# Expert tiles as pairs of 256 rows: gate and up weights become the stationary operand, copied per half expert, and the first tile comes eight chunks later

## The edit

Rows of an expert are planned in pairs of tiles (256 rows): 8192/256 + 7 = 39 pairs, so 78 steps in place of 71. A step is now one half (256) of an expert's 512 inner columns for all 256 rows of a pair. Its share of the split weights, 512 KB, is copied beforehand inside the on-chip memory to one of four buffers. Gate and up products have 128 weight columns stationary and the 256 rows moving, so that the hidden values come out turned; the four transposes and ScalarE's copy of them go. Down products of the two steps of a pair gather in one bank. The plan and the tiles start with group 2 instead of group 1, and the tiles enter at chunk 48 instead of 40. One stage is added between the split of a tile and its gate product. The diff, cut to its core:

```diff
+ROWS2 = 2 * P
-MOE_TILES = T * TOPK // P + E - 1
+PAIRS = T * TOPK // ROWS2 + E - 1
+MOE_TILES = 2 * PAIRS
-SLOTS = 8
+SLOTS = 4
+PLAN_FROM = 2
-LAST_FROM = SLOTS * (LAST - 1)
+LAST_PAIR = SLOTS * (LAST - PLAN_FROM)
+LAST_FROM = 2 * LAST_PAIR
-TILE_FROM = STEADY
+TILE_FROM = STEADY + CHUNKS
...
-        w_hi = sb("w_hi", [P, 2, NW], F32R)
-        w_lo = sb("w_lo", [P, 2, NW], F32R)
+        w_split = sb("w_split", [P, B, 2, 2, WP], F32R)
+        w_now = ring("w_now", [P, 2, 2, WP], F32R, n=NWN)          # NWN = 4
...
-            for q in range(TILE_FROM - 2, ALL):
+            for q in range(STEADY - 2, ALL):
...
-                i = tile(q, -2)
+                i = tile(q, 1)
+                if i is not None:
+                    half = sp.value_load(woff[0:1, i // 2:i // 2 + 1], min_val=0, max_val=(E - 1) * INTER)
+                    if i >= NWN:
+                        sp.wait_ge(sm["u_ps"], i - NWN + 1)
+                    sp.dma_start(w_now[i % NWN][:, :, :, :].rearrange("p l j n -> p (l j n)").bitcast(F32),
+                                 w_flat[:, bass.ds(half + i % 2 * WP, WP), :].rearrange("p n f -> p (n f)")
+                                 ).then_inc(wn_in[i % NWN], 16)
+                i = tile(q, -3)
...
-                mm(bank[:, :], t_hi[i2][:, :], w_hi[:, j, w], start=True, stop=False)
-                mm(bank[:, :], t_hi[i2][:, :], w_lo[:, j, w], start=False, stop=False)
-                return mm(bank[:, :], t_lo[i2][:, :], w_hi[:, j, w], start=False, stop=True)
+            def gate_up(j, bank, i):
+                w, hi, lo = w_now[i % NWN], t_hi[i // 2 % 2], t_lo[i // 2 % 2]
+                for c in range(2):
+                    to, cs = bank[:, c * ROWS2:(c + 1) * ROWS2], slice(c * P, (c + 1) * P)
+                    mm(to, w[:, 0, j, cs], hi[:, :], start=True, stop=False)
+                    mm(to, w[:, 1, j, cs], hi[:, :], start=False, stop=False)
+                    last = mm(to, w[:, 0, j, cs], lo[:, :], start=False, stop=True)
+                return last
...
-                i = tile(q, 3)
+                i = tile(q, 4)
...
+                    if i % 2 == 0:
+                        pe.wait_ge(sm["tlo_done"], i + 2)
+                    pe.wait_ge(wn_in[i % NWN], turn(i, NWN))
...
-                    for c in range(NC):
-                        last = nc.tensor.transpose(ps_h(i)[:, c * P:(c + 1) * P],
-                                                   hid[i % 2][:, c * P:(c + 1) * P], ident)
-                    last.then_inc(sm["hT_ps"], 1)
...
-                    for c in range(NC):
-                        last = mm(ps_y, hidT[i % 2][:, c * P:(c + 1) * P],
-                                  wd[:, bass.ds(w + c * P, P)], start=(c == 0), stop=(c == NC - 1))
+                    if i % 2 == 0 and i >= 2:
+                        pe.wait_ge(sm["ysb_done"], i - 2 if i >= FREE + 4 else i)
+                    for t in range(2):
+                        for c in range(2):
+                            last = mm(ps_y(i)[:, t, :], hid[i % 2][:, c * ROWS2 + t * P:c * ROWS2 + (t + 1) * P],
+                                      wd[:, bass.ds(w + (i % 2 * 2 + c) * P, P)],
+                                      start=(i % 2 == 0 and c == 0 and t == 0), stop=(i % 2 == 1 and c == 1 and t == 1))
...
-                    A(hidT[i % 2][:, :], ps_h(i)[:, :], ACT.Copy).then_inc(sm["hT_sb"], 1)
```

More of the change, by code:

```diff
@@ L24 @@
 ROW = D + 4
-REGION = T + P
+ROWS2 = 2 * P
+REGION = T + ROWS2
 PAD_ROW = E * REGION
-X_ROWS = PAD_ROW + P
+X_ROWS = PAD_ROW + ROWS2
 Y_ROWS = T * TOPK
-MOE_TILES = T * TOPK // P + E - 1
+PAIRS = T * TOPK // ROWS2 + E - 1
+MOE_TILES = 2 * PAIRS
 TOKEN_TILES = T // P
@@ L44 @@
 CHUNKS = 8
-SLOTS = 8
+SLOTS = 4
 LAST = GROUPS - 1
-LAST_FROM = SLOTS * (LAST - 1)
-LAST_SLOTS = MOE_TILES - LAST_FROM
+PLAN_FROM = 2
+LAST_PAIR = SLOTS * (LAST - PLAN_FROM)
+LAST_FROM = 2 * LAST_PAIR
+LAST_SLOTS = PAIRS - LAST_PAIR
 FILL = 5
 STEADY = CHUNKS * FILL
-TILE_FROM = STEADY
+TILE_FROM = STEADY + CHUNKS
 def plan_of(i):
-    return min(i // SLOTS + 1, LAST)
+    return min(i // (2 * SLOTS) + PLAN_FROM, LAST)
 X_LOADS = [(0, 2), (2, 4), (4, 8), (8, 12), (12, 16)]
@@ L77, in constants @@
     c[:, C_BASE:C_BASE + E] = np.arange(E) * REGION
-    c[:, C_SLOT:C_SLOT + LAST_SLOTS] = np.arange(LAST_SLOTS) * P
+    c[:, C_SLOT:C_SLOT + LAST_SLOTS] = np.arange(LAST_SLOTS) * ROWS2
     c[:, C_CUM:C_CUM + E * E] = np.tril(np.ones((E, E))).reshape(-1)
@@ L97 @@
 NWD = 8
+NWN = 4
 NXT = 3
@@ L195, in block_kernel @@
         ereg = sb("ereg", [1, LAST_SLOTS])
-        woff = sb("woff", [1, MOE_TILES], I32)
-        rowoff = sb("rowoff", [1, MOE_TILES], I32)
+        woff = sb("woff", [1, PAIRS], I32)
+        rowoff = sb("rowoff", [1, PAIRS], I32)
         fill_at = sb("fill_at", [1, E], I32)
-        fill = sb("fill", [P, ROW])
+        fill = sb("fill", [P, 2, ROW])
         NW = E * INTER
         WP = NW // B
-        w_hi = sb("w_hi", [P, 2, NW], F32R)
-        w_lo = sb("w_lo", [P, 2, NW], F32R)
+        w_split = sb("w_split", [P, B, 2, 2, WP], F32R)
+        w_flat = w_split[:, :, :, :, :].rearrange("p i l j n -> p (i l j n)").bitcast(F32).rearrange("p (n f) -> p n f", f=4)
+        w_now = ring("w_now", [P, 2, 2, WP], F32R, n=NWN)
         wd = sb("wd", [P, NW])
[L207 to L213, removed]
         th = ring("th", [P, INTER])
         hid = ring("hid", [P, INTER])
-        hidT = ring("hidT", [P, INTER])
+        w_raw = [wd[:, k * 2 * WP:(k + 1) * 2 * WP].rearrange("p (j n) -> p j n", j=2) for k in range(NWD)] + [
+            a[:, :].rearrange("p (j n) -> p j n", j=2) for a in th + hid]
+        xrow = ring("xrow", [P, ROW], n=XR)
+        tn, t32 = [b2_wide, minus_mean], [bv_wide, b1_wide]
+        t_hi = ring("t_hi", [P, ROWS2], F32R)
+        t_lo = ring("t_lo", [P, ROWS2], F32R)
         ysb = ring("ysb", [P, D], n=RING)
-        YB = NT * TOPK * D
-        yin = [w_lo[:, b * YB // NW, b * YB % NW:b * YB % NW + YB].bitcast(F32).rearrange(
+        yin = [w_split[:, b, 1, :, :].rearrange("p j n -> p (j n)").bitcast(F32).rearrange(
             "p (t k d) -> p t k d", t=NT, k=TOPK) for b in range(B)]
@@ L260, in block_kernel @@
         ps_u = lambda i: banks[2 + two(i)]
-        ps_h = lambda i: banks[4 + two(i)]
+        ps_y = lambda i: banks[4 + (1 if i >= FREE and i // 2 % 2 else 0)][:, 0:2 * D].rearrange("p (t d) -> p t d", t=2)
         ps_x = banks[6][:, 0:P]
-        ps_y = banks[6][:, P:2 * P]
         ps_z = lambda b: banks[b % 8][:, 0:NT * D].rearrange("p (t d) -> p t d", t=NT)
@@ L279, in block_kernel @@
                  "plan_step ends_done plan_done fill_ready fill_done dup_done cr_done whi_done wlo_done wlo2_done "
-                 "tn_done xr_ps t32_done thi_done tlo_done g_ps u_ps th_done ga_done hid_done hT_ps hT_sb y_ps ysb_done "
+                 "tn_done xr_ps t32_done thi_done tlo_done g_ps u_ps th_done ga_done hid_done y_ps ysb_done "
                  "yadd_done z_done st3_done mv3_done var3_done rs3_done shift3_done o_done").split()
@@ L287, in block_kernel @@
         xt_in, x_in = sems("xt_in", NXT), sems("x_in", len(X_LOADS))
-        w_in, sent = sems("w_in", NWR), sems("sent", GROUPS)
+        w_in, wn_in, sent = sems("w_in", NWR), sems("wn_in", NWN), sems("sent", GROUPS)
         xr_in, y_sent, y_in, o_sent = sems("xr_in", RING), sems("y_sent", RING), sems("y_in", YR), sem("o_sent")
@@ L309, in tile @@
             return i if 0 <= i < MOE_TILES else None
-        ALL = TILE_FROM + MOE_TILES + 7
+        ALL = TILE_FROM + MOE_TILES + 8
         @block.sync
@@ L355, in _ @@
             sp.wait_ge(sm["fill_ready"], 3)
-            sp.dma_start(expert_rows[PAD_ROW:PAD_ROW + P, :], fill[:, :]).then_inc(sm["fill_done"], 16)
+            two_of = lambda rows: rows.rearrange("(p two) d -> p two d", two=2)
+            sp.dma_start(two_of(expert_rows[PAD_ROW:PAD_ROW + ROWS2, :]), fill[:, :, :]).then_inc(sm["fill_done"], 16)
             load_xt(5)
             FILL_FROM = CHUNKS * LAST + 25
-            for q in range(TILE_FROM - 2, ALL):
+            for q in range(STEADY - 2, ALL):
                 g = at(q, -7)
@@ L370, in _ @@
                             sp.wait_ge(sm["ends_done"], 1)
-                        end = sp.value_load(fill_at[0:1, e:e + 1], min_val=0, max_val=X_ROWS - P)
-                        sp.dma_start(expert_rows[bass.ds(end, P), :], fill[:, :]).then_inc(sm["fill_done"], 16)
-                i = tile(q, -2)
+                        end = sp.value_load(fill_at[0:1, e:e + 1], min_val=0, max_val=X_ROWS - ROWS2)
+                        sp.dma_start(two_of(expert_rows[bass.ds(end, ROWS2), :]), fill[:, :, :]).then_inc(sm["fill_done"], 16)
+                i = tile(q, 1)
[7 more added lines that the diff above has]
+                i = tile(q, -3)
                 if i is not None:
                     k = plan_of(i)
-                    if i % SLOTS == 0 and i <= LAST_FROM:
-                        for g in range(k + 1) if k == 1 else (k,):
```

(83 more changed lines are left out.)

5 lines of the change are left out of this document (removed).

## The computation

```python
# x: (16, 256, 128) float32; H = 128, 8 experts, top 2, inner width 512
x = layernorm(x + attention(x))                  # one head of width 128
h = x + layer_norm(x, g1, b1) @ attn_w.T
t = layer_norm(h, g2, b2).reshape(4096, 128)
logits = t @ gate_w.T                            # (4096, 8)
top_vals, top_idx = top_k(logits, 2); rw = softmax(top_vals)
for e in range(8):
    g = t @ gate_proj[e].T                       # (4096, 512)
    u = t @ up_proj[e].T
    out += comb[:, e:e+1] * ((silu(g) * u) @ down_proj[e].T)
return layernorm(h + out)
```

## Baseline

| | us |
|---|---|
| median of 3 runs | 357.41 (356.64 to 358.24) |
| the profiled execution's own time | 359.61 |
| its span | 357.8 |

### Profiler output for the unedited kernel

One profiled execution on the slowest core, in us unless ns is written; L12 is line 12 of the kernel. 1 busy time (PEld: TensorE's weight loads), 2 busy tenths in 40 slices (PEclk: granted clock), 3 DMA queues, 4 the chain that ended last, 5 costly groups with the idle time before them and its releaser, 6 DMA issues.

```text
span 357.8 us, 8603 instructions
## 1 busy us (share of the span) xinstructions
PE 313.7 (88%) x1988; PEld 269.6 (75%) x1988; DVE 256.4 (72%) x1041; ACT 238.3 (67%) x559; POOL 199.3 (56%) x239
## 2 busy tenths in 40 slices
PE   4877897848999989998999899899999999996870
PEld 3766786736888888887988788688888888874750
DVE  3498878888797869696977988766666766630670
ACT  2777755736866867677678678677777777750381
POOL 0182477856757646683787687686444443341470
PEclk9998998989999999999999999999999999999996
DMA  7980710125222121111212212332211111003951
GB/s 241 350 268 13 270 50 30 48 62 143 63 54 74 34 67 47 46 48 47 60 49 64 58 55 61 92 99 69 57 51 46 38 42 35 17 19 105 350 194 59
DMA packets 27871, 31.96 MB, mean 89 GB/s; under 512 B 4769, under 2 KB 21413, under 8 KB 27824
## 3 DMA queue, kind: packets, MB, share of 16 engines
q1 hardware_dynamic: 23504, 22.88, 21.4%
q0 software_dynamic: 4320, 8.53, 7.1%
HBM read 20.16 MB, written 11.68 MB: 89 GB/s over the span
## 4 chain that ended last, share of the span: by engine, by line
PE 59%; DVE 12%; issue 8%; ACT 6%; DMA 6%; POOL 6%; SPq 1%; POOLq 0%; ACTq 0%; DVEq 0%
PE bank L557 16%; PE bank L504 9%; PE bank L506 8%; PE bank L505 8%; PE bank L543 8%; POOL expert_rows L1383 3%; DMA w_lo<-moe_rows 2%; DVE hid L1225 2%; PE bank L567 2%; ACT xs L964 2%; PE bank L441 2%; PE bank L481 1%; ACT xs L765 1%; PE bank L457 1%; PE bank L448 1%
## 5 line engine op out<-in xcount | busy, mean ns | idle before, releaser
L1392 POOL DMA_INDIRECT moe_rows<-ysb,xrow x71 | 70.6, 994 | 84.5 <-ACT ysb L791 77.9
L557 PE MATMUL bank<-wd,hidT 128*128 x568 | 76.4, 277 | 3.6 <-ACT t L798 2.8
L1383 POOL DMA_INDIRECT expert_rows<-rows,place x64 | 63.1, 986 | 22.7 <-issue 13.5
L557 PEld LDWEIGHTS bank<-wd,hidT 128*128 128x128 f32 x568 | 69.0, 192 | 6.2 <-issue 5.9
L504 PE MATMUL bank<-w_hi,t_hi 128*128 x142 | 63.4, 446 | 5.3 <-DVE hid L1225 4.7
L506 PE MATMUL bank<-w_hi,t_lo 128*128 x142 | 56.7, 400 | 0.0
L505 PE MATMUL bank<-w_lo,t_hi 128*128 x142 | 56.3, 397 | 0.0
L804 ACT ACTIVATE th<-bank 128x512 f32<-128x512 f32 x71 | 42.6, 600 | 14.2 <-PE bank L506 13.9
L1225 DVE SCALAR_TENSOR_TENSOR hid<-th,bank 128x512 f32<-128x512 f32 x71 | 48.3, 680 | 3.8 <-ACT th L804 3.7
L1229 DVE TENSOR_TENSOR hid<-hid,bank 128x512 f32<-128x512 f32 x71 | 48.8, 687 | 2.5
L817 ACT ACTIVATE hidT<-bank 128x512 f32<-128x512 f32 x71 | 42.5, 599 | 10.9 <-PE bank L543 10.7
(11 more groups left out here) (163 smaller groups left out, 547.1 us busy)
## 6 DMA issues: line engine op xcount, KB each, us to landing
xrow<-expert_rows SPq DMA_DIRECT2D x71, 66.0 KB, 1.9
w_lo<-moe_rows SPq DMA_DIRECT2D x16, 256.0 KB, 4.8
wd<-weights SPq DMA_DIRECT2D x12, 256.0 KB, 5.9
xT<-xt SPq DMA_DIRECT2D x8, 256.0 KB, 4.8
wd<-weights SPq DMA_DIRECT2D x4, 512.0 KB, 5.3
out<-xs SPq DMA_DIRECT2D x16, 128.0 KB, 1.7
xs<-x SPq DMA_DIRECT2D x3, 512.0 KB, 5.2
moe_rows<-ysb,xrow POOLq DMA_INDIRECT x71, 2.3
```

The source lines that it names most:

```text
L557: last = mm(ps_y, hidT[i % 2][:, c * P:(c + 1) * P], wd[:, bass.ds(w + c * P, P)], start=(c == 0), stop=(c == NC - 1))
L1383: G.indirect_dma_start(out=expert_rows[:, :], out_offset=bass.IndirectOffsetOnAxis(ap=place[:, i, k:k + 1], axis=0), in_=rows[:, i, k, :], ...
L1392: G.indirect_dma_start(out=moe_rows[:, :], out_offset=bass.IndirectOffsetOnAxis(ap=xrow[i % XR][:, C_DST:C_DST + 1].bitcast(I32), axis=0), ...
```

## On the chip

Run time went up by 6.6%.

The changed kernel takes 381.87 us (median of 10 runs, 379.29 to 384.31), the kernel before 358.11 us beside it: ratio 1.066, 95% interval 1.062 to 1.070. It is 23.8 us slower. The profiled execution took 379.29 us, with a span of 377.4 us, 19.6 more than the span before.

The account below looks back on a forecast made before the run. The prediction took TensorE to set the pace wherever tiles run. It summed 3 us less work, 3 less stalls and 3 to 4 more idling to 355 us, with a range of 343 to 372.

Parts of the forecast that it names:

- TensorE sets the pace wherever tiles run: In the tile stretches: TensorE is the limit, busy all of 40 us with tiles alone and 38.6 of 40 beside attention.
- The copies fit: In each step's weight copy: 512 KB every 2.6 us, 200 GB/s, asked for three steps ahead, were expected to fit.
- Twelve pieces of 256 columns at 0.12 to 0.13 us, a step at 2.55: In gate and up products: twelve pieces instead of six, about 0.1 us more per step, making a step about 2.55 us.
- The padding eats what the transposes gave: Over all steps: 78 steps take 199 us of TensorE where 71 tiles took 202, despite 0.43 us of transposes removed each.
- Small stalls beside attention go, 3 us: In steps beside attention: ScalarE loses a copy, which should remove some small stalls, 3 us less.
- The later start is nearly paid back, 3 to 4 us stay: At the tiles' start: first gate product at about 90 instead of 79.0 us, nearly paid back, 3 to 4 us more idling.
- The range, 343 to 372 us: For the whole kernel: slow end about 372 us if weight loads or copies don't hide, steps at 2.8 us; slower 0.38.

## Afterwards

### Why the prediction was wrong

**The main cause of the slowdown is SyncE's instruction stream.** SyncE is the engine that issues the loads and copies, in order. The change gives it one more register load with its range check, and one more DMA issue per step, for the weight copy. In the changed kernel SyncE then needs 2.66 us per step, and TensorE, undisturbed, 2.45. With the offsets loaded once per pair instead of once per step and their range checks left out, and every byte still copied, the kernel took 366.2 us instead of 381.9, and TensorE was busy for 40.0 of 40 us after attention where it had been for 37.7. That is 15.6 of the 23.8 us lost (12.4 of 19.6 by the spans of the profiled executions). Most of the rest is the later start of the tiles: put alone on the kernel before, it cost 8 to 9 us.

**The steps of the argument, one by one:**

- *TensorE sets the pace wherever tiles run.* True of the kernel before in its late tiles, false of the changed one. This is the step that failed. I had taken TensorE's own time for the pace, and never priced SyncE, because it carries no busy time on the page of the profile, and in the kernel before it had time to spare: it waited for ScalarE's norms 69.0 us in all. A step of SyncE's took 2.66 us, 0.21 more than one of TensorE's.
- *The copies fit.* I compared bytes per second and found room, and there was room: with SyncE relieved, 262 GB/s ran beside a full TensorE. What I left out is that each copy also has to be issued, by an engine that works in order, and that its address comes from a register load. With 512 KB copies that load took 557 ns (median). With every instruction kept and the copies cut to 64 KB it took 270 ns, SyncE's step was 2.37 us, TensorE's late steps fell to 2.43, and the kernel took 368.6 us. So the traffic did cost time, by slowing the issuing engine and not by holding back the data.
- *Twelve pieces of 256 columns at 0.12 to 0.13 us, a step at 2.55.* Right in kind; they started every 0.12 us and the step was 2.45, a little better. (The terms as given, 2.85 less 0.43 and 0.1 more, come to 2.52.) The weight loads, about 190 ns each, stayed hidden behind the matmuls: they would not fit between starts 0.12 us apart. The Trainium skill's page "TensorE: Matmul & The Clock Gate" says, under "Step-by-step: what each phase is for", that weight loads can be pulled ahead of matmuls in flight; these starts agree.
- *The padding eats what the transposes gave.* Right. Leaving out four empty steps took the kernel with one load per pair from 366.2 to 357.8 us, so a step costs 2.1 to 2.4 us at the margin, and the seven added ones cost 15 to 17. The 0.40 us saved per step would be worth 17.6 us over the 44 steps that follow attention, about the same.
- *Small stalls beside attention go, 3 us.* No sign of it. From 120 to 160 us TensorE was busy for 37.4 of 40 us in the changed kernel, with SyncE relieved too, and for 38.6 in the kernel before. Beside attention the first 30 steps took 3.56 us each, and 3.79 in the kernel before with the tiles moved eight chunks later: 0.23 saved and not 0.40. What holds them is open.
- *The later start is nearly paid back, 3 to 4 us stay.* The direction was right and the size wrong. Put alone on the old kernel, the later entry of the tiles made it 1.023 times as long, 8 to 9 us. The first gate product came at 94.8 us in the changed kernel, not at 90. One part is a row misread: the send at 81.1 us in the kernel before is the fifth of group 2's eight, and the last went out there at 88.6; in the changed kernel the last went out at 82.9 and landed at 85.2. The other part is a hole. TensorE's order puts the ranks of attention group 3 (the places of its tokens among their experts' rows) ahead of products whose input had landed at 52.5 us, and TensorE stood still for 9.8 us. The granted clock was then 0.50, that is 1.2 GHz, from 76 to about 92 us. The Trainium skill's page "TensorE: Matmul & The Clock Gate", under "What's actually happening", gives that level for an idle TensorE, and the trace agrees. What the ranks wait for shows in the trace too. VectorE works until 77.4 us, then waits 2.7 us for a root on GpSimd, which starts only at 79.0 because GpSimd first sends rows of group 2, and then picks the experts until 82. No run took the hole away, so its share of the 8 to 9 us isn't measured.
- *The range, 343 to 372 us.* Its slow end stood for copies or weight loads that don't hide, at 2.8 us per step; by the terms given, 355 plus 19, it should have been 374. The measured mean after attention is 2.81, but that is in part luck: the weight loads hid, the copies had the bandwidth, and the mean is made of steps of 2.45 us, of later ones held by SyncE, and of two of 4.5 and 4.8 us. What carried the time past the range was the later start, which I had in the sum at less than half its price, and the stalls that did not shrink: 355 us, 15.6 for SyncE, 5 more for the start and 3 for the stalls make 379, an estimate from these terms.

The terms measured singly: with SyncE's loads relieved the change is 1.019 times the kernel before (1.011 to 1.027), and the late start alone is 1.023 times (1.016 to 1.031). Their last gate products start at 324.9 and 325.4 us. Pairs, turned weights and padding together are therefore close to neutral, where the sum had them at 6 us less with the stalls. They are not exactly separable: a stretch of nine steps at the end of attention, 4 us or more too long, stayed in every version of the changed kernel, and neither asking for rows later nor spreading the writes that fill up the experts' regions shortened it. The trace puts it down to SyncE once more: in that stretch it waits for nobody, and with two such writes between them its copies start 4.4 to 5.3 us apart. That is read from the trace and tested by no run, so the cause stays open.

### What to carry to other kernels

When a change adds a DMA per step, price the issuing engine as well as the bytes: sum its register loads, checks and issues from start to start, with the traffic that will run beside them, and lay that beside the step of the pacing engine. An engine without busy time can be the bottleneck; the sign is a wait on a DMA whose landing time is short while its issuer waits for nobody. When the start of a stage is moved, look at what the in-order engines do in the gap; a hole there also costs the clock for what follows.

### What the runs showed of the hardware

- A register load on SyncE from on-chip memory (`TENSOR_LOAD` in the trace) took 270 ns (median) beside 64 KB copies and 557 ns beside 512 KB copies, up to 0.88 us; where it was made once per pair of steps, it took 849. It was slow when it fell into a copy's transfer: in the changed kernel the other register load, 0.54 us after the start of a copy's issue and with the DMA engines 6% busy, took 268 ns. Two further register operations of 152 ns and 18 ns make up the range check. The Trainium skill's page "DMA: Bandwidth & Descriptors", under "Latency and other measured facts", gives a floor of about 600 ns for `tensor_load`; here loads of 262 ns were seen, so the measurement decides.
- A DMA issue cost SyncE 0.50 us for the copy and 0.34 us for the row load, whether the copy carried 512 or 64 KB.
- The Trainium skill's page "Trainium Kernel Development and Optimization", under "Key Constraints", says that issuing DMAs from several engines saves only the issuing time, since the transfers share the same engines. The issuing engine's time is just what was short here: its loads, checks and issues took 2.66 us per step against TensorE's 2.45. No run moved the copies to another engine, so whether that would serve as well wasn't tried.
- Copies within on-chip memory, with 262 GB/s over all transfers and a DMA share of 0.76, left TensorE at 40.0 of 40 us.
